# Post-norm transformer layer on eight cores: the norm output of a chunk's last down tile is written behind the next chunk's first gate and up tile, and the attention of chunks 3 and 4 begins two beats on

## Chip, cores and metric

The kernel runs on the 8 cores of one Trainium2 chip, each on its own 2048 of the 16384 rows, with no traffic between cores. The metric is the device time of the slowest core in microseconds, as a median of several executions.

## What is computed

The reference, cut to what matters (x is 16384 x 1024, 16 heads of 64 that share one key and value head, windows of 256 rows):

```
q = x @ q_w.T;  k, v = split(x @ kv_w.T)
per window of 256 rows and head:  a = softmax(q k^T / 8) v
x = layernorm(x + a @ proj_w.T + proj_b)
h = silu(x @ wg.T) * (x @ wu.T)          # wg, wu: int8 * 1/127, 3072 x 1024
x = layernorm(x + h @ wd.T)              # wd: int8 * 1/127, 1024 x 3072
```

## The kernel before

A core's 2048 rows are four chunks of 512, called chunks 1 to 4 here (c = 0 to 3 in the code). `make_order` writes out one list of steps, and each engine's program walks that list in order and issues its own part of each step. So the list fixes the order on every engine, and semaphores do the rest. The list is written in **beats**: one beat is one step of eight matmuls of 128x512 on TensorE (a gate tile `G`, an up tile `U`, half a projection `proj`, a sixth of a down tile `down`).

After a first part (all queries, keys and values, and the attention and projection of chunk 1) comes, for each chunk c, `chunk(c)`: 24 gate and up pairs, with two projection tiles of chunk c+1 after m = 17 and m = 20, then four down tiles, with the other two projection tiles between them. That is 80 beats. Into these beats `attend(c+1, beat)` places the attention of the next chunk, in pieces with a period of six beats: two score units `S` (PSUM banks 4, 5 and 6, 7) and their row maxima `max` (DVE L720), exponentials `exp` (ACT L864), the normalisation `norm` (DVE L728 and L732), a DMA transpose `ATD` on SyncE's queue, and `AV`, twelve beats behind the scores (copied out by ACT at L875). The last chunk has no attention beside it.

Gate, up, projection and down tiles turn over three PSUM banks (0, 1, 2). A `U` step on DVE is two instructions: L777 takes the gate's bank after ACT's tanh (L890) and frees it; L782 takes the up tile's bank and frees it. A tile therefore claims the bank of the tile three places ahead of it in TensorE's order. DVE, ACT and GpSimd each work in order.

The end of a down tile is: two instructions at L678 on DVE (sum with the residual, bank freed) and a small one (L685), the square on ACT (L843), two small ones on GpSimd (L944, L947: the inverse deviation), and then `out2`, which is L692 on DVE and waits for GpSimd, and `store`, a DMA on SyncE's queue. `later(n, fin)` puts `out2` and `store` n beats behind the tile's last beat; `flush()` at a chunk's end puts at once what is still due. `bias` (DVE L761) adds the projection's bias into the residual tile of the next chunk; `out1` (also L692) is the first norm's output.

These are the lines that place a down tile's output and the attention:

```
        for s in range(NSUB):
            put("down", c, t, s, lo, hi, first)
            if s == NSUB - 1:
                later(2, fin)
    ...
        for beat, _ in enumerate(chunk(c)):
            attend(c + 1, beat)
            tick()
        flush()
```

Of the kernel before, what the change touches and what calls it, by code (L numbers as in the profile page):

```python
# [25 lines left out]
NTC = CT // 128  # L26
# [9 lines left out]
NU = 16  # L36
# [39 lines left out]
def make_order():  # L76
# [7 lines left out]
    def put(*step):  # L84
        order.append(step)

    def later(n, f):
        late.append((clock[0] + n, f))

    def tick(n=1):  # L90
        clock[0] += n
        now = [f for (at, f) in late if at <= clock[0]]
        late[:] = [(at, f) for (at, f) in late if at > clock[0]]
        for f in now:
            f()

    def flush():
        while late:
            tick()
# [9 lines left out]
    def next_pair():  # L109

        if len(pool) == 4:
            b = min((0, 2), key=lambda i: max(taken[i:i + 2]))
            pair = [b, b + 1]
        else:
            pair = sorted(sorted(pool, key=lambda i: taken[i])[:2])
        first = int(taken[pair[1]] < taken[pair[0]])
        taken[pair[first]] = clock[0]
        taken[pair[1 - first]] = clock[0] + 0.5
        return pair[0], pair[1], first
# [24 lines left out]
    def attend(c, beat):  # L144


        u0 = NU * c
        p, r = divmod(beat - LAG, PERIOD)
        if r == 0 and 0 <= p < NU // 2:
            put("AV", u0 + 2 * p)  # L150
        p, r = divmod(beat, PERIOD)
        u = u0 + 2 * p
        if p < NU // 2:
            if r == 0:
                put("S", u, 4)
                put("S", u + 1, 6)
                put("max", u, 4)
                put("exp", u, 4)
            if r == 1:
                put("max", u + 1, 6)  # L160
            if r == 2:
                put("exp", u + 1, 6)
                put("norm", u)
                put("ATD", u)
            if r == NORM2:
                put("norm", u + 1)
                put("ATD", u + 1)
# [13 lines left out]
    def down(c, t):  # L181
        lo, hi, first = next_pair()

        def fin():
            put("out2", c, t)
            put("store", c, t)
        for s in range(NSUB):
            put("down", c, t, s, lo, hi, first)
            if s == NSUB - 1:
                later(2, fin)  # L190
            yield s

    for gm in range(NWGU):
# [23 lines left out]
    def chunk(c):  # L217


        for m in range(HC):  # L220
            yield from gu(c, m)
            if m in (8, 10):
                put("x0", c + 1, (m - 8) // 2)
            if m in (14, 16):
                put("bias", c + 1, (m - 14) // 2)
            if m in (17, 20):
                yield from project(c + 1, 0 if m == 17 else 1)
        for t in range(NTC):
            yield from down(c, t)
            if t < 2:  # L230
                yield from project(c + 1, t + 2)
# [33 lines left out]
    pool.remove(3)  # L265
    for c in range(NCK - 1):
        for beat, _ in enumerate(chunk(c)):
            attend(c + 1, beat)
            tick()
        flush()  # L270

    c = NCK - 1
    for m in range(HC):
# [2 lines left out]
    for t in range(NTC - 1):  # L276
        for _ in down(c, t):
            tick()
# [51 lines left out]
def build_program():  # L330
# [10 lines left out]
    y_d = nc.dram_tensor("y", [T, DM], F32, kind="ExternalOutput").ap()  # L341

    order = make_order()
    turn = bank_turns(order)
    pair = {use_of(s): s[-3:] for s in order if s[0] in ("proj", "down")}
# [738 lines left out]
```

## Time and profile before

| | us |
|---|---|
| median of three runs (699.1 to 700.81) | 699.11 |
| span of the profiled execution, slowest core (3) | 697.2 |
| spans of all cores | 695.4 to 697.2 |
| TensorE busy | 678.9 (97%) |
| DVE busy | 380.9 (55%) |
| ACT busy | 251.2 (36%) |
| GpSimd busy | 89.8 (13%) |

The span runs from the first to the last instruction of a core; the measured time holds some 1.9 us more around it (699.11 against 697.2). No time of its own stands with the profiled execution, so what is worked out on the span is carried over to the median as a difference. A matmul's duration (379 ns) is its latency; matmuls follow each other every 0.216 us.

### The profile page before, as it was taken

The page shows a single profiled execution, that of the slowest core. Times are in us where ns is not written, and L with a number is a line of the kernel's source. Part 1 is how long each engine was busy: PE and PEld are TensorE (multiplying, and loading weights), DVE is VectorE, ACT ScalarE, POOL GpSimd, SP SyncE. Part 2 cuts the span into 40 slices and gives each one's busy share as a digit, 9 for nine tenths or more (in the row PEclk, how much of TensorE's full clock was granted, in tenths as well). Part 3 has the DMA queues.
Part 4 walks back from the last instruction along what each step waited for, and adds up shares of the span by engine and source line. Part 5 has one row for each costly group of instructions (what it writes and reads, how often), then busy time and mean ns, then how long its engine had stood idle before and what let it go on. Part 6 is the DMA issues. An engine that isn't in the chain of part 4 may idle for free.

```text
span 697.2 us, 11467 instructions; the slowest of 8 cores (695.4 to 697.2 us)
## 1 busy us (share of the span) xinstructions
PE 678.9 (97%) x3614; PEld 313.3 (45%) x3614; DVE 380.9 (55%) x831; ACT 251.2 (36%) x735; POOL 89.8 (13%) x193
## 2 busy tenths in 40 slices
PE   6899989999999999999999999999999999999996
PEld 4445444444444444444444444444444444444442
DVE  0678763867784335777772427678853333344223
ACT  1465642545462123454541205454621211111102
POOL 6002001111011011111110101111110011110000
PEclk9999999999999999999999999999999999999998
DMA  8999902679677113888582216897771235443011
GB/s 122 169 187 291 335 31 76 199 194 231 164 174 174 47 47 125 208 198 226 115 240 70 77 46 199 178 248 177 145 204 36 55 121 158 150 158 109 1 61 60
DMA packets 85450, 101.15 MB, mean 145 GB/s; under 512 B 65808, under 2 KB 65808, under 8 KB 84368
## 3 DMA queue, kind: packets, MB, share of 16 engines
q0 software_dynamic: 17280, 67.90, 34.7%
q1 hardware_dynamic: 67968, 32.25, 22.1%
q8 instruction: 31, 0.51, 0.3%
q14 instruction: 27, 0.22, 0.1%
q10 hardware_dynamic: 144, 0.26, 0.1%
HBM read 56.62 MB, written 8.39 MB: 93 GB/s over the span
## 4 chain that ended last, share of the span: by engine, by line
PE 91%; DMA 4%; DVE 2%; issue 1%; POOL 1%; ACT 1%; DVEq 0%; POOLq 0%; ACTq 0%
PE ps L469 61%; PE ps L646 22%; DMA xb<-xfc 4%; PE ps L581 2%; PE ps L545 2%; PE ps L656 1%; PE ps L561 1%; DVE nm L720 1%; POOL hbuf L930 1%; PE ps L503 1%; PE ps L477 0%; ACT eb L864 0%; DVE eb L732 0%; PE ps L609 0%; DVE tb L777 0%
## 5 line engine op out<-in xcount | busy, mean ns | idle before, releaser
L469 PE MATMUL ps<-xb,wgu_sb 128*128 128x512 bf16 x1536 | 338.2, 379 | 1.5 <-DVE tb L777 1.2
L469 PEld LDWEIGHTS ps<-xb,wgu_sb 128*128 128x128 bf16 x1536 | 147.8, 98 | 183.6 <-issue 9.6
L646 PE MATMUL ps<-wdres,hbuf 128*128 128x512 bf16 x720 | 157.6, 379 | 0.0
L864 ACT ACTIVATE eb<-ps,nm 128x256 bf16<-128x256 f32 x256 | 117.8, 474 | 60.0 <-DVE nm L720 59.8
L890 ACT ACTIVATE tb<-ps 128x512 f32<-128x512 f32 x96 | 57.2, 596 | 161.4 <-PE ps L469 161.4
L646 PEld LDWEIGHTS ps<-wdres,hbuf 128*128 128x128 bf16 x720 | 70.2, 98 | 84.8 <-issue 0.6
L777 DVE SCALAR_TENSOR_TENSOR tb<-tb,ps 128x512 f32<-128x512 f32 x96 | 65.6, 684 | 56.9 <-ACT tb L890 56.8
L720 DVE TENSOR_REDUCE nm<-ps 128x4 f32<-128x1024 f32 x64 | 78.0, 1219 | 32.4 <-PE ps L545 32.3
L843 ACT ACTIVATE x2s<-rb,ln 128x1024 bf16<-128x1024 f32 x31 | 35.6, 1148 | 157.1 <-DVE ln L685 157.0
L957 POOL DMA_DIRECT2D wgu_sb<-wgu x96 | 51.7, 543 | 238.5 <-PE ps L469 238.3
L782 DVE SCALAR_TENSOR_TENSOR hbuf<-tb,ps 128x512 bf16<-128x512 f32 x96 | 66.1, 688 | 25.8 <-PE ps L469 22.0
L678 DVE SCALAR_TENSOR_TENSOR rb<-ps,x2s 128x512 f32<-128x512 f32 x30 | 20.7, 690 | 81.0 <-PE ps L646 81.0
L732 DVE TENSOR_SCALAR eb<-eb,rr 128x256 bf16<-128x256 bf16 x256 | 56.1, 283 | 7.3 <-DVE rr L728 0.5
L469 PE MATMUL ps<-wpsb,qo 128*128 128x512 bf16 x256 | 58.7, 379 | 1.3 <-ACT qo L875 0.9
L864 ACT ACTIVATION_READ_ACCUMULATOR eb<-ps,nm 128x1 f32 x256 | 52.7, 206 | 0.0
L944 POOL TENSOR_SCALAR ln<-ln 128x1 f32<-128x1 f32 x31 | 5.9, 191 | 294.3 <-ACT x2s L843 294.3
L469 PEld LDWEIGHTS ps<-wpsb,qo 128*128 128x128 bf16 x256 | 24.5, 98 | 31.0 <-issue 2.6
L692 DVE TENSOR_SCALAR rb<-rb,ln 128x1024 f32<-128x1024 f32 x15 | 12.6, 839 | 37.4 <-POOL ln L947 37.4
L875 ACT ACTIVATE qo<-ps 128x512 bf16<-128x512 f32 x32 | 19.1, 597 | 34.4 <-PE ps L581 34.3
L469 PE MATMUL ps<-xb,hbuf 128*128 128x512 bf16 x128 | 29.5, 380 | 0.7 <-DMA hbuf<-wq 0.7
L678 DVE SCALAR_TENSOR_TENSOR rb<-ps,rb 128x512 f32<-128x512 f32 x32 | 21.4, 684 | 2.0 <-PE ps L469 1.8
L692 DVE TENSOR_SCALAR x2s<-rb,ln 128x1024 bf16<-128x1024 f32 x16 | 12.9, 809 | 16.0 <-POOL ln L947 15.9
(81 smaller groups left out, 313.8 us busy)
## 6 DMA issues: line engine op xcount, KB each, us to landing
wgu_sb<-wgu POOLq DMA_DIRECT2D x96, 512.0 KB, 4.6
rb<-xtm SPq DMA_DIRECT2D x16, 512.0 KB, 6.8
y<-rb SPq DMA_DIRECT2D x15, 512.0 KB, 2.7
wdres<-wd POOLq DMA_DIRECT2D x3, 2048.0 KB, 17.4
hbuf<-wq POOLq DMA_DIRECT2D x8, 256.0 KB, 15.3
wpsb<-wp POOLq DMA_DIRECT2D x2, 1024.0 KB, 41.1
rb<-brep POOLq DMA_DIRECT2D x4, 512.0 KB, 12.9
xb<-xfc POOLq DMA_DIRECT2D x2, 512.0 KB, 8.1
```

Of the source, the lines that this page charges most:

```text
L469: last = t.matmul(out, lhs, rhs, start=i == 0, stop=i == len(pieces) - 1, tile_position=tpos)
L646: mm = t.matmul(bank(b), H_v[:, k, ti * 128:(ti + 1) * 128], wd_sb[:, k, n * 512:(n + 1) * 512], start=k == 0, stop=k == HC - 1)
L678: v.scalar_tensor_tensor(r[:, half], bank(b), scale, other[:, half], ALU.mult, ALU.add, accum_out=st[:, col:col + 1]).then_inc(free[b], 1)
L692: v.tensor_scalar(dst, rb_sb[:, rb, :], st[:, 1:2], st[:, 3:4], ALU.add, ALU.mult).then_inc(s_out, 1)
L720: v.tensor_reduce(nm_sb[:, u % 4, :], bank2(b).rearrange("p a (t u) -> p (a t) u", t=2), AX.X, ALU.max, negate=True).then_inc(s_max, 1)
L732: mul = v.tensor_scalar_mul(e_sb[:, u % NE, x, :], e_sb[:, u % NE, x, :], rr_sb[:, u % 4, x:x + 1])
L777: v.scalar_tensor_tensor(tb_sb[:, gm % NTB, :], tb_sb[:, gm % NTB, :], 1.0, bank(b)[:, 0:CT], ALU.add, ALU.mult).then_inc(free[b], 1)
L782: v.scalar_tensor_tensor(H_v[:, m, :], tb_sb[:, gm % NTB, :], 0.5 * FS * FS, bank(bu), ALU.mult, ALU.mult).then_inc(free[bu], 1)
L843: s.activation(x2s_sb[:, x2_slot(c, ti), :], rb_sb[:, rb, :], AF.Square, bias=st[:, 1:2], accum_out=st[:, 2:3]).then_inc(s_sq, 1)
L864: ex = s.activation(e_sb[:, u % NE, x, :], bank(b + h)[:, wt * 256:(wt + 1) * 256], AF.Exp, bias=nm_sb[:, u % 4, x:x + 1], accum_out=sums_ ...
L890: s.activation(tb_sb[:, gm % NTB, :], bank(b)[:, 0:CT], AF.Tanh, scale=0.5 * FS).then_inc(s_tanh, 1)
L957: g.dma_start(wgu_sb[:, gm % NWGU, :, :, :], wgu_d[gm % HC, :, :, :].rearrange("p a (k f) -> p a k f", k=DC)).then_inc(d_wgu[gm % NWGU], 16)
```

## The change

`flush()` at the end of each chunk is gone, and a chunk's last down tile has its `out2` and `store` three beats behind its last beat instead of two. Since the beats now run on into the next chunk, these two steps come behind that chunk's first `G` and `U`. The attention placed into chunk 2's and chunk 3's beats (that of chunks 3 and 4) gets its beat number less two, so each of its pieces comes two beats later; the attention of chunk 2, placed into chunk 1's beats, stays. The new lower bound in `attend` keeps the beats -2 and -1 empty.

```
@@ -150,7 +150,7 @@
             put("AV", u0 + 2 * p)
         p, r = divmod(beat, PERIOD)
         u = u0 + 2 * p
-        if p < NU // 2:
+        if 0 <= p < NU // 2:
             if r == 0:
                 put("S", u, 4)
                 put("S", u + 1, 6)
@@ -187,7 +187,7 @@
         for s in range(NSUB):
             put("down", c, t, s, lo, hi, first)
             if s == NSUB - 1:
-                later(2, fin)
+                later(3 if t == NTC - 1 else 2, fin)
             yield s
@@ -265,9 +265,8 @@
     for c in range(NCK - 1):
         for beat, _ in enumerate(chunk(c)):
-            attend(c + 1, beat)
+            attend(c + 1, beat - (2 if c > 0 else 0))
             tick()
-        flush()
```

The kernel has one line less, so lines from 267 on have a number lower by one after the change (L777 becomes L776, and so on).

On DVE, at the boundary between chunk 1 and chunk 2, before (the first row is the residual sum of chunk 1's last down tile; rb<-rb is `out2`, nm is `max`, tb and hbuf are the two instructions of a `U`):

```order
L678 SCALAR_TENSOR_TENSOR rb,ln<-ps,x2s 128x512 x2
L685 TENSOR_SCALAR ln<-ln 128x1
L692 TENSOR_SCALAR rb<-rb,ln 128x1024
L720 TENSOR_REDUCE nm<-ps 128x4
L777 SCALAR_TENSOR_TENSOR tb<-tb,ps 128x512
L782 SCALAR_TENSOR_TENSOR hbuf<-tb,ps 128x512
L720 TENSOR_REDUCE nm<-ps 128x4
```

And at the same place after the change:

```order
L677 SCALAR_TENSOR_TENSOR rb,ln<-ps,x2s 128x512 x2
L684 TENSOR_SCALAR ln<-ln 128x1
L776 SCALAR_TENSOR_TENSOR tb<-tb,ps 128x512
L781 SCALAR_TENSOR_TENSOR hbuf<-tb,ps 128x512
L691 TENSOR_SCALAR rb<-rb,ln 128x1024
L719 TENSOR_REDUCE nm<-ps 128x4
L776 SCALAR_TENSOR_TENSOR tb<-tb,ps 128x512
L781 SCALAR_TENSOR_TENSOR hbuf<-tb,ps 128x512
L719 TENSOR_REDUCE nm<-ps 128x4
```

The first gate and up tile's two instructions now stand ahead of the norm output, and the first maximum has moved behind both.

On TensorE, at the same boundary, before (hbuf with wdres is the down tile, wgu_sb the gate and up tiles, eight matmuls each; krep with qo are the two score units) and then after:

```order
L646 MATMUL ps<-wdres,hbuf 128x512 x96
L469 MATMUL ps<-xb,wgu_sb 128x512 x8
L545 MATMUL ps<-krep,qo 128x256 x8
L469 MATMUL ps<-xb,wgu_sb 128x512 x48
L545 MATMUL ps<-krep,qo 128x256 x8
```

```order
L645 MATMUL ps<-wdres,hbuf 128x512 x96
L468 MATMUL ps<-xb,wgu_sb 128x512 x24
L544 MATMUL ps<-krep,qo 128x256 x8
L468 MATMUL ps<-xb,wgu_sb 128x512 x48
L544 MATMUL ps<-krep,qo 128x256 x8
```

The scores come behind three gate and up tiles instead of one; the number of matmuls is the same.

On DVE, at the second `bias` of chunk 3's rows, around m = 16 of chunk 2, before and then after (rr and eb are `norm`):

```order
L782 SCALAR_TENSOR_TENSOR hbuf<-tb,ps 128x512
L761 TENSOR_TENSOR rb<-rb,brep_sb 128x1024
L728 RECIPROCAL rr<-sums 128x4
L732 TENSOR_SCALAR eb<-eb,rr 128x256 x4
L777 SCALAR_TENSOR_TENSOR tb<-tb,ps 128x512
```

```order
L719 TENSOR_REDUCE nm<-ps 128x4
L760 TENSOR_TENSOR rb<-rb,brep_sb 128x1024
L727 RECIPROCAL rr<-sums 128x4
L731 TENSOR_SCALAR eb<-eb,rr 128x256 x4
L776 SCALAR_TENSOR_TENSOR tb<-tb,ps 128x512
```

The `bias` kept its place among the gate and up tiles while the attention moved under it: it stood ahead of the second `norm` of a period, and stands now between the second `max` and the first `norm`.

## Rows read from the trace of the kernel before

**Rows 1.** Spans of the cores: span, mean granted TensorE clock.

```profile
core 3: 697.2 us, clock 0.997
```

**Rows 2.** The page: the chain that ended last, share of the span by engine.

```profile
PE 91%; DMA 4%; DVE 2%; issue 1%; POOL 1%; ACT 1%; DVEq 0%; POOLq 0%; ACTq 0%
```

**Rows 3.** Waits of TensorE: who waited for whom, total, times, longest.

```profile
PE ps L469 <- DVE tb L777: 1.2, 2, 0.6
```

**Rows 4.** Timeline of TensorE, chunk 2: start, duration, instructions, idle before.

```profile
269.62 0.61 PE L545 MATMUL ps<-krep,qo 64*128 64x256 bf16 x8
270.17 3.63 PE L469 MATMUL ps<-xb,wgu_sb 128*128 128x512 bf16 x16
274.39 7.20 PE L469 MATMUL ps<-xb,wgu_sb 128*128 128x512 bf16 x32 [0.59 <-DVE tb L777]
281.52 0.61 PE L545 MATMUL ps<-krep,qo 64*128 64x256 bf16 x8
...
292.53 0.63 PE L581 MATMUL ps<-at,vt 128*64 128x256 bf16 x8
...
328.33 8.81 PE L469 MATMUL ps<-xb,wgu_sb 128*128 128x512 bf16 x40
...
341.64 8.80 PE L469 MATMUL ps<-xb,wgu_sb 128*128 128x512 bf16 x40
```

**Rows 5.** The chain that ended last, by time: start, duration, what.

```profile
247.24 20.72 PE ps L646 x96
...
418.58 0.54 PE ps L545 x8
...
430.48 0.54 PE ps L545 x8
...
565.74 5.18 PE ps L469 x24
...
648.90 31.08 PE ps L646 x144
```

**Rows 6.** Timeline of the other engines at the boundary of chunks 1 and 2.

```profile
268.07 0.69 DVE L678 SCALAR_TENSOR_TENSOR rb<-ps,x2s 128x512 f32<-128x512 f32 x1 [4.48 <-PE ps L646]
...
269.19 1.15 ACT L843 ACTIVATE x2s<-rb,ln 128x1024 bf16<-128x1024 f32 x1 [8.77 <-DVE ln L685]
...
270.33 0.57 ACT L890 ACTIVATE tb<-ps 128x512 f32<-128x512 f32 x1
...
271.58 0.94 DVE L692 TENSOR_SCALAR rb<-rb,ln 128x1024 f32<-128x1024 f32 x1 [2.49 <-POOL ln L947]
272.44 1.20 DVE L720 TENSOR_REDUCE nm<-ps 128x4 f32<-128x1024 f32 x1
...
273.57 0.67 DVE L777 SCALAR_TENSOR_TENSOR tb<-tb,ps 128x512 f32<-128x512 f32 x1
```

**Rows 7.** Windows: busy PE, PEld, DVE, ACT, POOL; PEclk, DMA share, GB/s.

```profile
267.80:274.40 6.60, 6.01 (x34) 2.52 (x33) 3.63 (x7) 2.33 (x6) 1.82 (x4) 1.00 0.21 67
```

**Rows 8.** Timeline of DVE around the second bias addition of chunk 2.

```profile
333.21 0.68 DVE L777 SCALAR_TENSOR_TENSOR tb<-tb,ps 128x512 f32<-128x512 f32 x1
...
334.60 1.22 DVE L761 TENSOR_TENSOR rb<-rb,brep_sb 128x1024 f32<-128x1024 f32 x1
```

**Rows 9.** Timeline behind the first projection tile of chunks 1 and 2.

```profile
192.65 8.90 PE L469 MATMUL ps<-xb,wgu_sb 128*128 128x512 bf16 x40
...
197.09 0.69 DVE L777 SCALAR_TENSOR_TENSOR tb<-tb,ps 128x512 f32<-128x512 f32 x1 [1.16 <-ACT tb L890]
...
345.79 0.69 DVE L777 SCALAR_TENSOR_TENSOR tb<-tb,ps 128x512 f32<-128x512 f32 x1 [0.86 <-ACT tb L890]
```

**Rows 10.** Timeline at chunk 2's last AV, and its transposes' landing time.

```profile
373.51 5.35 PE L646 MATMUL ps<-wdres,hbuf 128*128 128x512 bf16 x24
373.68 0.60 ACT L875 ACTIVATE qo<-ps 128x512 bf16<-128x512 f32 x1 [6.82 <-PE ps L581]
...
DMA to landing us min/median/max: 3.4/3.6/3.7
```

More of the change, by code:

```diff
@@ L152, in attend @@
         u = u0 + 2 * p
-        if p < NU // 2:
+        if 0 <= p < NU // 2:
             if r == 0:
@@ L189, in down @@
             if s == NSUB - 1:
-                later(2, fin)
+                later(3 if t == NTC - 1 else 2, fin)
             yield s
@@ L267, in make_order @@
         for beat, _ in enumerate(chunk(c)):
-            attend(c + 1, beat)
+            attend(c + 1, beat - (2 if c > 0 else 0))
             tick()
-        flush()
     c = NCK - 1
```

## The prediction

> **What bounds the kernel now.** I read the spans of the cores first: the slowest core has 697.2 us at a granted clock of 0.997 [rows 1], so no core is held back by its clock. Then the chain that ended last: TensorE holds 91% of it [rows 2]. From chunk 1's first gate tile on, the kernel is one stream of matmuls, and an edit can win only where that stream has a hole. So the third view is TensorE's waits: on the banks of the gate and up tiles it waited twice, 0.6 us each, for DVE's L777 [rows 3]. The timeline says where: behind the first score units of chunk 2, idle 0.59 us before 274.39 [rows 4], and once more at the same place of chunk 3.
>
> The idle time is not the whole loss, since the pipeline also empties. I take the loss from the distance between steps that should repeat. From the first scores of chunk 2 to the next scores is 281.52 - 269.62 = 11.90 us, for eight score matmuls and 48 of a gate or up tile; the same work takes 292.53 - 281.52 = 11.01 us one period later [rows 4]. The loss is 0.89 us. In chunk 3 it is 430.48 - 418.58 = 11.90 us, so 0.89 us again [rows 5]. Chunk 4 has 384 gate and up matmuls and nothing else: 648.90 - 565.74 = 83.16 us. The pace of 96 down matmuls is 20.72 / 96 = 0.2158 us each, so 384 should take 82.88 us; 0.28 us is lost [rows 5]. No wait is listed there, so this third figure is the softest.
>
> The cause, in order [rows 6]: DVE's last residual sum at 268.07, ACT's square from 269.19 to 270.34, GpSimd's two instructions, and DVE's norm output only at 271.58, after 2.49 us of idle time. ACT's tanh of the first gate tile was ready at 270.90, but its L777 stands behind norm output (0.94) and maximum (1.20) and ends at 273.57 + 0.67 = 274.24. TensorE's next up tile needs that bank and starts at 274.39, so 0.15 us passes from the end of L777 to the first matmul; I use that 0.15 below.
>
> **The change part by part.** Nothing is added or removed: the same instructions in another order.
>
> *The norm output behind the first up tile.* Take the old clock of chunk 2. The first gate tile ends at 269.62 (where the scores began). Now the up tile runs to 271.35 and the second gate tile to 273.08 (eight matmuls are 1.73 us each), the scores take 0.54 us [rows 5], and the second up tile wants the first gate tile's bank at 273.62. On DVE, L777 can start when the tanh is done, at about 270.97, and ends at 271.64: the bank is free 1.8 us early, where it was late. L782 follows to about 272.4, the norm output to about 273.3 (it was ready to go at 271.58), and the first maximum starts with the scores, at about 273.7, and ends at 274.9. L777 of the second pair ends at about 275.6; its bank is wanted two tiles behind 273.62, at 277.08. So nothing waits, and from there the period is the one that takes 11.01 us. At chunk 4 there are no scores; L777 again goes ahead of the norm output. All three losses should go: 0.89 + 0.89 + 0.28 = 2.06 us.
>
> What the norm output now covers: it stood in DVE's idle time, and stands now between L782 and the maximum, where DVE has some 1.3 us free (272.4 to 273.7) for its 0.94. Its store on SyncE's queue is some 1.7 us later, and that residual tile is next written a whole chunk on. Cost nothing. At the end of chunk 4 nothing changes.
>
> *The attention two beats later.* This is a shift by one gate and up pair, so in the plain stretches all engines see the same pattern as before. It differs where something else stays put: the bias additions, the projection tiles, and the end of the attention.
>
> First, the bias addition of 1.22 us, whose second one in each of the chunks 2 and 3 now falls between the second maximum and the first normalisation. In the block around 333 us [rows 8], L777 at 333.21 would come later by 1.22 less the 0.08 that neighbours overlap, so at 334.35, and end at 335.03; with the 0.15, its bank is good at 335.18. It is wanted by the fifth tile of the row at 328.33, at 328.33 + 32 x 0.2158 = 335.24 [rows 4]. A margin of 0.06 us, twice. I take the cost as nothing; if it fails, the cost is what DVE is late beyond that.
>
> Second, the tiles behind a projection. Behind the first projection tile of chunk 2, L777 ends at 345.79 + 0.69 = 346.48 and its bank is good at 346.63 [rows 9], wanted 24 matmuls behind 341.64, at 346.82 [rows 4]: a margin of 0.19 us. With the shift the scores move from between the halves of the first projection tile (the maxima then crowd DVE) to between those of the second, so this narrow place moves there and is paid once per chunk as before. Chunk 1 shows what happens when it fails: L777 came at 197.09 after 1.16 us of idle time, where chunk 2's had 0.86, its bank was good at 197.93 instead of the wanted 197.83, and the 40 matmuls took 8.90 instead of 8.80 us [rows 4, 9]. I count 0.10 there as unchanged, since chunk 1 is not touched.
>
> Third, the end. The last AV stood three beats ahead of the projection that reads it, and stands one beat ahead now. ACT's copy ends at 373.68 + 0.60 = 374.28, in a stream where eight matmuls from 373.51 end at 375.24 [rows 10]: 0.8 us to spare with the 0.15. The copy had been waited for with ACT idle 6.82 us, so nothing is queued ahead of it. The last transposes land in at most 3.7 us [rows 10] against the six beats (10.4 us) between the AV that releases them and their own AV. On SyncE's queue the loads of the next residual tiles stand behind transposes that wait for a later AV, by two beats at most (3.5 us); their readers, the bias additions, are several beats away, and not on the stream of matmuls.
>
> **The sum.** 697.2 - 2.06 = 695.1 us of span; carried to the median, 699.11 - 2.06 = 697.05, say 697.1 us.
>
> **The clock across the holes.** The granted clock is 1.00 in the window with the hole, 267.80 to 274.40 [rows 7], the full 2.4 GHz, and the 32 matmuls behind it took 7.20 us [rows 4], which is full pace (6.91) plus the filling of the pipeline. So a hole costs its own length and no more, and the sum stays at 2.06. The Trainium skill (TensorE: Matmul & The Clock Gate, "A second HAM failure mode: psum-queue depth-cycling") says that short idle times between groups of matmuls that cycle through PSUM banks can make the clock swing between half and full rate. By that rule the matmuls behind each hole would run slower as well, and the sum would be larger than 2.06; the trace does not agree.
>
> **Rivals.**
> - *The narrow places fail.* For: margins of 0.06 and 0.19 us, and chunk 1, where DVE was 0.3 us later than the same step of chunk 2 for no reason in the profile. Against: chunks 2 and 3 show no such hole now. Two places with the bias addition cost up to 0.3 - 0.06, two behind the second projection up to 0.3 - 0.19: 0.1 to 0.7 us together, so 697.2 to 697.8; typically 697.5.
> - *The boundary waits all the same*, at another tile, because the norm output still stands in the middle of DVE's queue: the change doesn't do what it says. It would need DVE to be 1.5 us later than worked out. 698.5 to 699.1.
> - *Slower: the last AV holds up the projection.* With one beat instead of three between them, a copy on ACT that is later than 0.8 us stops TensorE, once in each of two chunks. It eats the gain when it is 1.8 us late each time, and decides for slower beyond 0.3% at 2.9 us late: 701.2. Against it stands ACT's idle 6.82 us ahead of that copy [rows 10].
> - *The clock comes back too.* Were the clock at half rate behind a hole, 32 matmuls would take 13.8 instead of 6.9 us, and closing two holes would give up to 13.8 us more: 683. The rows show no such thing (7.20 us, clock 1.00), so 0.01. This is what the rule of the Trainium skill on psum-queue depth-cycling would make of it.
> - *More than worked out*: a filling of the pipeline that I counted too low. Below 696.7.
>
> **How the numbers follow.** Forecast (696.8 to 697.3) 0.62; narrow places 0.24; boundary waits all the same 0.06; slower 0.03; clock 0.01; more 0.04. A change of under 0.3% (2.1 us, so 697.0) is about what a measurement of this kernel can't tell from none, and my forecast lies almost on that line. Of the forecast's 0.62 I give 0.33 to just beyond it; with the 0.05 of the last two that is 0.38 for faster. Same is 0.29 + 0.24 + 0.06 = 0.59, slower 0.03. The range leaves out the boundary case, the slower one and the tails: 696.4 to 698.3.
>
> **What would show it.** TensorE's waits on DVE's L777 (L776 then) gone or under 0.2 us in all; the first scores of chunk 2 to the next at about 11.0 us; chunk 4's gate and up part at 82.9 us; and no new wait at the projections or at the bias additions. Wrong would be: a new row of waits of TensorE for DVE or ACT of 0.3 us or more, or a copy at L875 that a projection waits for.

## The result, and the profile after

The changed kernel takes 697.71 us (median of 13 runs, 696.62 to 754.52) against 699.14 us (13 runs). Without the slow runs, in which one die shows a lower granted clock (731.98 and 754.52 us here), the ratio is 0.9976, 95% interval [0.9968, 0.9984]. That is 1.7 us less, 1.1 to 2.2 by the interval. The prediction said 697.1 in a range of 696.4 to 698.3 and gave a change of under 0.3% the largest chance, 0.59; both hold. Measured once more, beside 20 further runs of the kernel before, the ratio is 0.9976 once more, [0.9966, 0.9985].

The waits of TensorE in the changed kernel, the whole list (core 1, the slowest):

```profile
PE ps L480 <- POOL identB L921: 4.3, 1, 4.3
PE ps L502 <- DMA xb<-xfc: 2.8, 2, 1.4
PE ps L502 <- DMA x2s<-wkv: 1.4, 1, 1.4
PE ps L468 <- ACT qo L874: 0.9, 1, 0.9
PE ps L560 <- DVE eb L731: 0.8, 1, 0.8
PE ps L468 <- DVE krep L702: 0.3, 1, 0.3
PE ps L544 <- ACT eb L863: 0.3, 1, 0.3
PE ps L468 <- issue: 0.2, 1, 0.2
```

The row that named L777 [rows 3] has no successor (it would name L776). What is left lies in the first part, ahead of the first gate tile. The timeline of TensorE, in the place of [rows 4]:

```profile
268.43 5.34 PE L468 MATMUL ps<-xb,wgu_sb 128*128 128x512 bf16 x24
273.70 0.61 PE L544 MATMUL ps<-krep,qo 64*128 64x256 bf16 x8
...
284.71 0.61 PE L544 MATMUL ps<-krep,qo 64*128 64x256 bf16 x8
...
421.70 0.61 PE L544 MATMUL ps<-krep,qo 64*128 64x256 bf16 x8
...
432.71 0.61 PE L544 MATMUL ps<-krep,qo 64*128 64x256 bf16 x8
```

Scores to scores is 284.71 - 273.70 = 11.01 us in chunk 2 and 432.71 - 421.70 = 11.01 in chunk 3, where it was 11.90: the 0.89 us is gone twice. And the chain that ended last, in the place of [rows 5]:

```profile
120.31 1.89 PE ps L468 x8
...
564.59 82.88 PE ps L468 x384
647.47 31.08 PE ps L645 x144
678.55 10.37 PE ps L655 x48
```

Chunk 4's gate and up part is one unbroken piece of 82.88 us, to the hundredth what 384 matmuls were to take. From the first gate tile to the last down tile it is 678.55 - 120.31 = 558.24 us. Before, the same two rows were

```profile
119.70 1.89 PE ps L469 x8
...
679.98 10.37 PE ps L656 x48
```

so 560.28 us: 2.04 us saved, against 2.06 in the sum. The other cores of the two profiled executions say the same: the stream takes 560.26 to 560.28 us before and 558.23 to 558.24 after on all eight, so these 2.04 us are not scatter. The boundary on the other engines, in the place of [rows 6]:

```profile
268.70 0.69 DVE L677 SCALAR_TENSOR_TENSOR rb<-ps,x2s 128x512 f32<-128x512 f32 x1 [4.48 <-PE ps L645]
...
270.96 0.57 ACT L889 ACTIVATE tb<-ps 128x512 f32<-128x512 f32 x1
...
271.64 0.69 DVE L776 SCALAR_TENSOR_TENSOR tb<-tb,ps 128x512 f32<-128x512 f32 x1 [1.92 <-ACT tb L889]
...
273.03 0.81 DVE L691 TENSOR_SCALAR rb<-rb,ln 128x1024 f32<-128x1024 f32 x1
...
274.27 1.23 DVE L719 TENSOR_REDUCE nm<-ps 128x4 f32<-128x1024 f32 x1 [0.42 <-PE ps L544]
```

From the residual sum to L776 it is 271.64 - 268.70 = 2.94 us; it was 273.57 - 268.07 = 5.50. DVE still has 0.42 us free behind the norm output. That output takes 0.81 us now and took 0.94 before.

### The profile page after: what moved, and what is told of

It is laid out like the page before. It is cut to its first block, busy times and chain, and to the rows that moved or that the text cites. A ratio compares the mean times of both kernels' runs of the same rounds, so it can differ in the third digit from the quotient of the medians.

```text
span 695.3 us, 11467 instructions; the slowest of 8 cores (693.5 to 695.3 us)
## 1 busy us (share of the span) xinstructions
PE 677.6 (97%) x3614; PEld 313.3 (45%) x3614; DVE 380.0 (55%) x831; ACT 251.1 (36%) x735; POOL 89.8 (13%) x193
## 4 chain that ended last, share of the span: by engine, by line
PE 92%; DMA 4%; DVE 1%; POOL 1%; issue 1%; ACT 1%; DVEq 0%; POOLq 0%; ACTq 0%
PE ps L468 61%; PE ps L645 22%; DMA xb<-xfc 4%; PE ps L580 2%; PE ps L544 2%; PE ps L655 1%; PE ps L560 1%; POOL hbuf L929 1%; PE ps L502 1%; PE ps L476 0%; DVE nm L719 0%; ACT eb L863 0%; DVE eb L731 0%; PE ps L608 0%; DVE at L738 0%
## 5 line engine op out<-in xcount | busy, mean ns | idle before, releaser
L776 DVE SCALAR_TENSOR_TENSOR tb<-tb,ps 128x512 f32<-128x512 f32 x96 | 65.5, 682 | 57.7 <-ACT tb L889 57.7
L842 ACT ACTIVATE x2s<-rb,ln 128x1024 bf16<-128x1024 f32 x31 | 35.6, 1148 | 156.9 <-DVE ln L684 156.8
```

The costliest lines, as they stand in the source:

```text
L776: v.scalar_tensor_tensor(tb_sb[:, gm % NTB, :], tb_sb[:, gm % NTB, :], 1.0, bank(b)[:, 0:CT], ALU.add, ALU.mult).then_inc(free[b], 1)
L842: s.activation(x2s_sb[:, x2_slot(c, ti), :], rb_sb[:, rb, :], AF.Square, bias=st[:, 1:2], accum_out=st[:, 2:3]).then_inc(s_sq, 1)
```

## The experiments

In the table, "stream" is the time from the start of the first gate tile to that of the last down tile's 48 matmuls, the two rows of the chain above, each on that run's slowest core. Each ratio is against runs of the kernel before that were taken beside it.

| kernel | stream, us | median, us | ratio to before |
|---|---|---|---|
| before | 560.28 | 699.14 | |
| the change | 558.24 | 697.71 | 0.9976 [0.9968, 0.9984] |
| norm output alone | 558.24 | 696.85 | 0.9967 [0.9956, 0.9979] |
| shift alone | 558.50 | 697.06 | 0.9975 [0.9965, 0.9985] |
| more DVE work | 559.26 | 698.66 (one run) | |
| AV a beat later | 568.21 | 707.49 (one run) | |
| three small instructions | 558.12 | 696.40 (one run) | |
| six small instructions | 558.11 | 698.99 (one run) | |
| norm output alone, thirty small | 558.12 | 697.16 | 0.9976 [0.9967, 0.9985] |
| the change again | 558.24 | 697.19 | 0.9976 [0.9966, 0.9985] |

**One half: the norm output.**

```
-            attend(c + 1, beat - (2 if c > 0 else 0))
+            attend(c + 1, beat)
```

> The change without its second half: the last down tile's norm output comes behind the next chunk's first gate and up tile, but no attention is shifted. Theory (the hole is DVE's order alone: L777 of the first pair stood behind norm output and maximum): the second up tile wants its bank 5.7 us behind the down tile's end, L777 now stands behind one maximum only and frees it at about 4.4 us, so the holes of chunks 2, 3 and 4 are all gone: scores to scores 11.0 us in chunks 2 and 3, the gate and up part of chunk 4 82.9 us, 2.06 us less than before, about 697.1 to 697.7, as the whole change. Narrowest point: the third up tile, by 0.14 us. Rival (both halves are needed): the scores between the first gate and up tile keep the maximum ahead of L777, and a hole of 0.3 us or more stays in chunks 2 and 3: 11.3 us or more.

The stream is 558.24 us, the same as with both halves. The chain shows chunk 2's start and chunk 4:

```profile
268.47 1.73 PE ps L468 x8
270.20 0.54 PE ps L544 x8
281.21 0.54 PE ps L544 x8
...
564.47 82.88 PE ps L468 x384
```

Scores after the first gate tile, as before the change, and 281.21 - 270.20 = 11.01 us to the next. The rival (both halves are needed) is out. The third up tile's margin was wider than expected: L776 ended at 276.28 + 0.68 = 276.96 and its bank was wanted at 277.58, so 0.47 us are left with the 0.15, not 0.14.

**The other half: the shift.** `later(2, fin)` and `flush()` as before, `attend(c + 1, beat - (2 if c > 0 else 0))` and the lower bound as in the change.

> The other half alone: attention of chunks 3 and 4 two beats later, the norm output where it was, ahead of the first pair. Theory: L777 stands behind the norm output only and ends 5.2 to 5.3 us behind the down tile's end, against a bank wanted at 5.7 us, since the scores now stand in between: the holes of chunks 2 and 3 go (11.0 us), but chunk 4, which has no attention, keeps its 0.28 (83.16 us). 1.78 us less than before: 697.4 to 697.9. Rival (the norm output must move): a hole at the second up tile stays in chunks 2 and 3.

```profile
268.36 5.18 PE ps L469 x24
273.54 0.54 PE ps L545 x8
284.55 0.54 PE ps L545 x8
...
564.36 5.18 PE ps L469 x24
...
647.51 31.08 PE ps L646 x144
```

The holes of chunks 2 and 3 are gone; chunk 4 takes 647.51 - 564.36 = 83.15 us and keeps its 0.27. The stream is 560.28 - 558.50 = 1.78 us shorter, as worked out. So at chunks 2 and 3 either half is enough, and only the norm output's place closes the third hole.

**More work at the narrow place.**

```
                     v.tensor_tensor(r, r, brep_sb[:, :], ALU.add).then_inc(s_bias, 1)
+                    if c > 1 and ti == 1:
+                        v.tensor_reduce(lt_sb[:, 10 + c:11 + c], brep_sb[:, 0:512],
+                                        AX.X, ALU.max)
```

> The changed kernel with one more DVE instruction, a row maximum over 512 columns whose result nothing uses, right behind the second bias addition of chunks 3 and 4 (the place with a margin of 0.06 us). Expected to take about 0.69 us, 0.61 net of the overlap. Theory (the margin is real and TensorE waits for what goes beyond it): a hole of 0.61 - 0.07 = 0.54 us at the second half of the first projection tile, in chunk 2 and in chunk 3, idle ahead of it for DVE's L777, and about 1.1 us in all. Rival (the place has more room than I read, as nothing of it shows in the whole time): no hole, or under 0.2 us.

```profile
336.05 1.22 DVE L760 TENSOR_TENSOR rb<-rb,brep_sb 128x1024 f32<-128x1024 f32 x1
...
337.19 0.68 DVE L762 TENSOR_REDUCE lt<-brep_sb 128x1 f32<-128x512 f32 x1
...
337.43 1.89 PE L468 MATMUL ps<-wpsb,qo 128*128 128x512 bf16 x8
...
338.85 0.68 DVE L779 SCALAR_TENSOR_TENSOR tb<-tb,ps 128x512 f32<-128x512 f32 x1
...
339.67 1.67 PE L468 MATMUL ps<-wpsb,qo 128*128 128x512 bf16 x7 [0.35 <-DVE tb L779]
```

L779 (L776 of the change) ends at 339.53, and TensorE goes on 0.14 us later. Its second half was due eight matmuls behind 337.43, at 339.16: a hole of 0.51 us, where 0.54 was expected. The stream is 1.02 us longer than the change's for two such places. L776 ended 1.51 us behind the start of the projection tile in the change (338.22 - 336.71) and L779 2.10 us behind it here, so DVE is 0.59 us later, and TensorE waits 0.51. What DVE is late beyond the margin, TensorE waits, one for one: the margin of 0.06 us is real.

**The slower rival, made on purpose.**

```
-        p, r = divmod(beat - LAG, PERIOD)
+        p, r = divmod(beat - LAG - (c > 1), PERIOD)
```

> The changed kernel with AV 13 beats behind the scores instead of 12 in chunks 2 and 3, so that the last AV stands right ahead of the projection that reads it. This is the slower rival of the prediction, made on purpose. Theory: ACT's copy ends 1.33 us behind the AV's start and 0.15 more pass, the AV itself takes 0.56, so the projection starts 0.92 us late, once in each of two chunks: 1.8 us, which puts the time back to about that of the kernel before. Rival (the projection has other room ahead of it): no hole.

The stream is 9.97 us longer than the change's, 5 us a chunk and not 0.9. This is the largest miss of the study. The timeline at the last AV of chunk 2:

```profile
379.13 0.63 PE L580 MATMUL ps<-at,vt 128*64 128x256 bf16 x8
379.31 0.69 DVE L677 SCALAR_TENSOR_TENSOR rb<-ps,x2s 128x512 f32<-128x512 f32 x1 [4.48 <-PE ps L645]
...
380.42 1.15 ACT L842 ACTIVATE x2s<-rb,ln 128x1024 bf16<-128x1024 f32 x1 [10.99 <-DVE ln L684]
381.57 0.58 ACT L874 ACTIVATE qo<-ps 128x512 bf16<-128x512 f32 x1
...
382.40 5.23 PE L468 MATMUL ps<-wpsb,qo 128*128 128x512 bf16 x16 [2.64 <-ACT qo L874]
```

One beat later the AV also comes behind the down tile's last step. The square of that tile (L842) then stands ahead of the copy in ACT's queue and waits for DVE's sum, so the copy starts 2.4 us behind the AV instead of 0.7. The hole is 382.40 - 379.69 = 2.71 us. And it has a second cost, in the windows (columns as in [rows 7]):

```profile
379.20:382.30 3.10, 0.56 (x8) 0.29 (x8) 0.92 (x3) 1.72 (x3) 0.32 (x2) 1.00 0.00 0
382.30:384.00 1.70, 1.60 (x4) 0.59 (x5) 0.81 (x1) 0.00 (x0) 0.42 (x1) 0.50 0.00 0
384.00:386.00 2.00, 2.00 (x7) 0.75 (x6) 0.00 (x0) 0.00 (x0) 0.00 (x0) 0.57 0.65 262
386.00:388.00 2.00, 2.00 (x11) 0.94 (x10) 1.99 (x4) 0.00 (x0) 0.00 (x0) 1.00 0.00 0
```

The granted clock is 0.50 (1.2 GHz) behind the hole, and the 16 matmuls of the projection take 5.23 us instead of 3.45: 1.78 us more. 2.71 + 1.78 = 4.49 of the 5 us; the rest is the AV standing apart from the scores in the other periods, some 0.1 us each (8.74 + 0.56 + 1.83 + 0.54 = 11.67 us a period, against 11.57).

The first cost is sure and the second is not. The hole comes twice on each of the eight cores, with the same 2.64 us of idle time in all 16 places. In 13 of them the clock fell to 0.50; in three (chunk 2 on cores 0 and 3, chunk 3 on core 2) it stayed at 1.00 and the 16 matmuls kept their pace. This is core 0 in chunk 2, with its window:

```profile
381.28 3.61 PE L468 MATMUL ps<-wpsb,qo 128*128 128x512 bf16 x16 [2.64 <-ACT qo L874]
381.28:382.98 1.70, 1.70 (x8) 0.78 (x9) 0.81 (x1) 0.00 (x0) 0.33 (x1) 1.00 0.00 0
```

There the late AV costs some 3.2 us and not 5, and the stream of core 0 is 566.59 us.

**Moving DVE's pauses: three and six small instructions.**

```
+            for i in range(3):        # 6 in the second kernel
+                v.memset(lt_sb[:, 12 + i:13 + i], 0.0)
             for step in order:
```

> The changed kernel with three small DVE instructions (memsets of unused columns) ahead of everything, while DVE waits for its first data. In the traces of all kernels so far DVE is some 0.3 to 0.4 us late at the same few instructions, counted from its start, on every core; the one in chunk 1 behind the first projection tile is on the path of TensorE (40 matmuls in 8.90 instead of 8.80 us). Theory (the lateness belongs to a place in DVE's instruction stream, not to the work there): three instructions more move it off L776 there, to L781 or the normalisation, and the 40 matmuls take 8.80 us; nothing else in chunks 1 to 4 changes. Rival (it is the work or a transfer at that time): 8.90 us as before.

> The same with six small instructions instead of three. Theory: the pause leaves chunk 1's place as well (8.80 us), and one of those in chunk 3 now falls right ahead of L776 behind the second bias addition, the place with a margin of 0.06 us: DVE is 0.35 late there, and TensorE has a hole of 0.2 to 0.3 us at the second half of chunk 3's first projection tile, which neither the changed kernel nor the run with three has. Rival: both runs read like the changed kernel.

First the changed kernel behind the first projection tile of chunk 1, then the one with three small instructions (L778 is its L776):

```profile
193.25 8.91 PE L468 MATMUL ps<-xb,wgu_sb 128*128 128x512 bf16 x40
...
197.72 0.69 DVE L776 SCALAR_TENSOR_TENSOR tb<-tb,ps 128x512 f32<-128x512 f32 x1 [1.17 <-ACT tb L889]
```

```profile
192.85 8.80 PE L468 MATMUL ps<-xb,wgu_sb 128*128 128x512 bf16 x40
...
196.94 0.69 DVE L778 SCALAR_TENSOR_TENSOR tb<-tb,ps 128x512 f32<-128x512 f32 x1 [0.75 <-ACT tb L891]
```

L776 comes 4.47 us behind the start of the 40 matmuls, L778 4.09, and the 0.1 us hole is closed; with six it is closed too. The lateness did not vanish, it moved. With six, the normalisation ahead of L778 waits 0.30 us behind its reciprocal (L729), where in the change it goes on after 0.10:

```profile
198.05 0.88 DVE L733 TENSOR_SCALAR eb<-eb,rr 128x256 bf16<-128x256 bf16 x4 [0.30 <-DVE rr L729]
```

Counted from 0 in DVE's records of the trace, its waits included, L776 in the change is record 571; with six small instructions ahead record 571 is the wait in front of L733. Same work, same loads, three or six instructions further on: the lateness belongs to a place in the instruction stream. The second half of the expectation failed. In the kernel with six, chunk 3 shows

```profile
485.40 1.22 DVE L762 TENSOR_TENSOR rb<-rb,brep_sb 128x1024 f32<-128x1024 f32 x1
...
487.60 0.68 DVE L778 SCALAR_TENSOR_TENSOR tb<-tb,ps 128x512 f32<-128x512 f32 x1
```

and no hole: L778 comes 2.20 us behind the bias addition, just as L776 does in the change (335.34 and 337.54 in chunk 2). That L778 is record 1339, six times 128 behind 571, so the late place is there and does not show: DVE works without a gap, and L778 starts before the normalisation has ended. The reading left is that such a pause shows only where DVE waits for work anyway; that is an argument from these two places, not shown by an experiment of its own. The Trainium skill (Runtime: NRT & Kernel Launch, "Instruction fetch mechanics") says that an engine's instructions are refilled in blocks and that crossing into the next is mostly hidden, which would fit both; no run here shows the fetch itself.

**A candidate for the best version.** The norm output alone, with thirty small instructions ahead.

> A candidate for the best version: only the norm output moved (no shift of attention), and thirty small instructions ahead of DVE's first, a number for which none of the pauses falls on a narrow place of chunks 1 to 4. Theory: no hole of TensorE from chunk 1 on but those at its very start; 40 matmuls in 8.80 us; 2.06 + 0.10 us less than before from chunk 1 on: about 696.8 to 697.2. Rival (the small instructions or the pauses moved within the first part cost more than 0.1 us there): as the run with the norm output alone, or slower by up to 0.5 us.

> The changed kernel itself once more, for a comparison on one chip with the candidate. Theory: the stream of chunks 1 to 4 is as long as with the norm output alone, 0.1 us longer than the candidate's; the medians differ by less than a run's scatter. 697.0 to 697.7. Rival (the shift of attention has a price the trace of one run does not show): 0.5 us or more above the candidate.

The candidate's stream is 558.12 us, 2.16 less than before, as worked out, and as short as with three or six small instructions. Its median is 697.16 us, the change's, measured again beside it, 697.19. The intervals of the change, its two halves and the candidate all overlap, so the times do not rank them. The norm output alone is the one to keep, by its trace: it has the whole 2.04 us on the stream with the smaller edit, and leaves the AV three beats ahead of its projection.

Why the medians scatter by more than the streams differ: in the run with six small instructions the first gate tile of the slowest core starts at

```profile
122.50 1.89 PE ps L468 x8
```

against 119.70 before and 120.31 after, with TensorE waiting 2.0 us once for a query weight on its way. The order of that first part is the same in all these kernels, but for the small instructions. Its length differs from core to core and run to run by more than the whole gain (in this run alone the first gate tile starts between 117.94 and 122.50 us), and the slowest core is the one measured.

## Why the prediction was right

**The bound and the cause** held: one stream of matmuls, three holes, and L777 behind norm output and maximum. **The sizes** held: 0.89 + 0.89 + 0.28 = 2.06 us expected, 2.04 found on the stream, which includes the softest term, chunk 4's, with no wait listed for it. It was right to take the loss from the distance of repeated steps: the waits listed 1.2 us, and 2.04 came back.

**The narrow places** held as margins. In the change L776 behind the bias addition ends at 337.54 + 0.68 = 338.22; with the 0.15 its bank is good at 338.37, wanted eight matmuls behind 336.71, at 338.44: 0.07 us to spare where 0.06 was worked out. Behind the second projection tile, which now has the scores, the row is

```profile
356.39 8.80 PE L468 MATMUL ps<-xb,wgu_sb 128*128 128x512 bf16 x40
```

with no hole. Chunk 1's 0.10 us stayed, as said (8.91).

**The end of the attention** held, and its rival was misjudged. The copy starts as soon as its AV is done:

```profile
376.70 1.90 PE L645 MATMUL ps<-wdres,hbuf 128*128 128x512 bf16 x8
376.87 0.60 ACT L874 ACTIVATE qo<-ps 128x512 bf16<-128x512 f32 x1 [10.43 <-PE ps L580]
```

It ends at 377.47, 0.97 us ahead of the projection at 378.44 (0.8 with the 0.15, as predicted). But the price of failing was written as lateness beyond 0.8 us. At one beat more the cost isn't a small step but 3.2 to 5 us a chunk, as the copy falls behind the square and, in 13 of 16 places, the clock falls behind the hole. The prediction's "nothing is queued ahead of it" was true for the change, and only there. The change stands one beat from that edge.

**The clock.** The hole of 0.77 us before (U tile due at 273.62, started at 274.39) left it at 1.00; the window behind it, 274.40 to 281.50, stands at 1.00 too. Closing it gave back 0.89 us, so the prediction's "its own length and no more" is 0.12 us short for the hole as timed here; its sum took the 0.89 from the repeated steps and was not touched by that. The Trainium skill (TensorE: Matmul & The Clock Gate, "A second HAM failure mode: psum-queue depth-cycling") says that short idle times between groups of matmuls can make the clock swing; the traces of these holes do not agree. The Trainium skill (TensorE: Matmul & The Clock Gate, "HAM oscillation — how this bites in real kernels") says that a long enough wait of TensorE drops the clock and the next matmuls start slow. The run with the late AV agrees in 13 of its 16 holes (0.50 behind 2.71 us) and not in the other three (1.00 behind the same 2.71 us).

**The size of the ratio** came out at 0.24% instead of 0.29%, 0.29% being inside the interval (0.16 to 0.32%). The stream gave its 2.04 us; what takes some of it away in the whole time is not shown run by run. In the profiled executions the first part was 0.61 us longer on the slowest core (120.31 against 119.70) and the part behind the stream 0.47 us shorter (16.75 against 17.22), and the first part scatters by more than that. For the same reason the median of 697.71 us lies above the forecast's own 696.8 to 697.3, where the prediction put the failed narrow places; the trace shows that they did not fail, and the same kernel measured again gave 697.19.

One thing the prediction did not see: the two halves of the change are not both needed. It worked out the boundary with both in place and never each alone, so it did not say that the shift brought the narrow places for nothing.

## What to carry to other kernels

Where one engine's stream sets the time, read its losses from the distance between steps that repeat, and subtract: the list of waits showed little over half of what came back. When a stall is an order within an engine's queue (an output that can wait, ahead of an instruction that frees a buffer), move that one instruction and work out each half of an edit alone before adding the other. Count a margin in the queue as well as in time: one step further the reader stood behind a different instruction, and 0.8 us of room became a loss of 3.2 to 5.

## What was not expected of the hardware

A hole of 2.71 us in TensorE's work was followed by a granted clock of 0.50 for some 3 us in 13 of 16 places and by 1.00 in the other three, with the same work around them. Behind the holes of 0.77 us (before) and 0.51 us (one more DVE instruction) the clock stayed at 1.00. DVE was late by 0.2 to 0.4 us at places of its instruction stream that stay where they are in the count of its records (571 or a multiple of 128 away from it, or the record behind), whatever instruction stands there; two of the late ones in the change are records 571 and 699. DVE's norm output took 0.94 us at the three boundaries before, where GpSimd had begun to issue a DMA 0.15 us ahead of it (271.43 and 271.58 at the first), and 0.81 us at the same boundaries after the change, where that had begun 0.98 us ahead.
